# A token tile's load and LayerNorm statistics moved between the two feed-forward loops, and the result summed in place

### What is the reference?

```python
def attn(x):                               # a 16-state linear scan along the sequence
    delta = sigmoid(x @ W_t.T + b_t) * 0.99 + 0.01
    Bu = x @ W_b.T + b_b
    h = scan(exp(A * delta), Bu)           # h[t] = a[t] * h[t-1] + Bu[t]
    y = h @ W_c.T + b_c + x * D
    return y @ W_o.T + b_o

def ffn(x):                                # bitlinear: ternary weights times a scale per row
    h = bitlinear(x, w_fc) + gate * (x @ v.T @ fast_b.T @ u.T)
    r = maximum(h, 0.0)
    return bitlinear(r * r, w_proj)

x = x + attn(layernorm(x))                 # x: 16 x 2048 x 1024, f32
x = x + ffn(layernorm(x))
```

### What does the change do?

front1 is split after the reciprocal standard deviation. Its first part (squares, cast, statistics) is emitted between ffnA and ffnB of tile i; its second part, front1b (the normalization into xn32 and its bf16 copy), after back1 of tile i+1. ffnB sums in place in xn32 and the store reads xn32. The load of tile j+2 into x_s is emitted after the first residual of tile j, the last reader of x_s, and no longer waits for a store; front1b waits for the store of the tile that had its xn32 buffer.

```diff
@@ emit_front1
         blk.scalar(_rstd)
         rs = ctr["s_S"]
 
+        return rs
+
+    def emit_front1b(j, rs):
+        p = j % 2
+        src = x_s[:, p]
+
         def _mults(ve, j=j, rs=rs):
             wait(ve, "vector", "s_S", rs)
+            if j >= 2:
+                wait(ve, "vector", "s_out%d" % (j % 2), 16 * ((j - 2) // 2 + 1))
             ve.tensor_tensor(out=qA, in0=mA, in1=rstdA, op=ALU.mult)
@@ emit_back1
         blk.vector(_wo_stt)
         wo_stt_done[j] = run["wo_stt"] = ws = ctr["s_V"]
+
+        if j + 2 < nt:
+            def _pref(g, j=j, ws=ws):
+                wait(g, "gpsimd", "s_V", ws)
+                assert inc(g.dma_start(out=x_s[:, j % 2], in_=xin_ap(j + 2)),
+                           x_sem(j), 16) == xin_count(j + 2)
+            blk.gpsimd(_pref)
@@ emit_ffnB
                 wait(ve, "vector", "s_T", fbd[oc])
-                inc(ve.tensor_tensor(out=x_s[:, p, oc], in0=xn32[:, p, oc],
+                inc(ve.tensor_tensor(out=xn32[:, p, oc], in0=xn32[:, p, oc],
                                      in1=pb[b][:], op=ALU.add), "s_V")
         blk.vector(_final)
         final_done[i] = run["final"] = ctr["s_V"]
 
         def _outd(g, i=i, p=p):
             wait(g, "gpsimd", "s_V", final_done[i])
-            out_done[i] = inc(g.dma_start(out=yout_ap(i), in_=x_s[:, p]),
+            out_done[i] = inc(g.dma_start(out=yout_ap(i), in_=xn32[:, p]),
                               "s_out%d" % (i % 2), 16)
         blk.gpsimd(_outd)
-
-        if i + 2 < nt:
-            def _pref(g, i=i):
-                wait(g, "gpsimd", "s_out%d" % (i % 2), out_done[i])
-                assert inc(g.dma_start(out=x_s[:, i % 2], in_=xin_ap(i + 2)),
-                           x_sem(i), 16) == xin_count(i + 2)
-            blk.gpsimd(_pref)
@@ the order of emission
-    emit_front1(0)
+    emit_front1b(0, emit_front1(0))
     emit_front2(0)
     s2 = emit_back1(0)
     emit_back2(0, s2)
-    emit_front1(1)
+    emit_front1b(1, emit_front1(1))
     emit_front2(1)
 
     for i in range(nt):
         emit_ffnA(i)
+        rs1 = emit_front1(i + 2) if i + 2 < nt else None
         emit_ffnB(i)
-        if i + 2 < nt:
-            emit_front1(i + 2)
         if i + 1 < nt:
             s2 = emit_back1(i + 1)
         if i + 2 < nt:
+            emit_front1b(i + 2, rs1)
             emit_front2(i + 2)
         if i + 1 < nt:
             emit_back2(i + 1, s2)
```

### What does the profiler show before the change?

How to read it: one execution, slowest core, us unless ns; L and a number is a source line. 1 busy time by engine, 2 the same in 40 slices (tenths; PEclk the granted TensorE clock), 3 DMA queues, 4 the chain that set the end, 5 groups by cost and what they waited for, 6 DMA issues and landing times.

```text
span 2321.9 us, 14881 instructions; the slowest of 8 cores (2310.5 to 2321.9 us)
## 1 busy us (share of the span) xinstructions
PE 1366.9 (59%) x5768; PEld 614.4 (26%) x5768; DVE 921.0 (40%) x933; ACT 333.6 (14%) x392; POOL 27.0 (1%) x42
## 2 busy tenths in 40 slices
PE   2444544141893479446944595459545963498598
PEld 0111344010341134112421242124212421143243
DVE  1777778456212621263116311641164106512410
ACT  1111122001300031002100210021002200220120
POOL 0000000000000000000000000000000000000000
PEclk9666777565897789777977797679867986799799
DMA  5222374400224022501350135012601360035024
GB/s 113 109 109 109 114 212 127 163 0 0 92 108 163 0 88 94 181 0 73 109 181 0 54 109 199 0 38 108 217 0 36 101 215 11 18 109 199 15 95 145
DMA packets 73237, 221.44 MB, mean 95 GB/s; under 512 B 4512, under 2 KB 37280, under 8 KB 54720
## 3 DMA queue, kind: packets, MB, share of 16 engines
q1 hardware_dynamic: 60208, 167.79, 21.3%
q0 software_dynamic: 12960, 52.69, 6.5%
HBM read 189.28 MB, written 33.55 MB: 96 GB/s over the span
## 4 chain that ended last, share of the span: by engine, by line
PE 54%; DVE 28%; DMA 9%; ACT 5%; issue 3%; DVEq 0%; POOL 0%; POOLq 0%; ACTq 0%; SPq 0%
PE pb L872 19%; PE pb L921 19%; PE pb L750 6%; PE pb L318 3%; DMA x_s<-xT 3%; DMA yT<-x_s 3%; DVE xn L610 2%; PE pb L431 2%; DVE xn L600 2%; DVE cb L344 2%; DVE xnb L538 2%; DVE cb L345 1%; DMA woT_b<-woT 1%; DVE xnb L769 1%; PE pb L546 1%
## 5 line engine op out<-in xcount | busy, mean ns | idle before, releaser
L872 PE MATMUL pb<-xnb,wcmb_st 128*128 128x512 bf16 x2048 | 461.8, 389 | 186.6 <-DVE xnb L851 177.7
L921 PE MATMUL pb<-r2b,wproj_st 128*128 128x512 bf16 x2048 | 454.0, 385 | 27.9 <-DVE r2b L901 26.8
L872 PEld LDWEIGHTS pb<-xnb,wcmb_st 128*128 128x128 bf16 x2048 | 203.4, 100 | 445.0 <-issue 217.1
L921 PEld LDWEIGHTS pb<-r2b,wproj_st 128*128 128x128 bf16 x2048 | 201.5, 99 | 280.4 <-issue 49.0
L901 DVE TENSOR_TENSOR r2b<-r2b 128x4096 bf16<-128x4096 bf16 x32 | 73.4, 2293 | 411.8 <-ACT r2b L893 411.8
L938 DVE TENSOR_TENSOR x_s<-xn,pb 128x512 f32<-128x512 f32 x64 | 44.0, 688 | 419.6 <-PE pb L921 419.6
L893 ACT ACTIVATE r2b<-pb 128x512 bf16<-128x512 f32 x256 | 153.1, 598 | 277.2 <-PE pb L872 277.1
L546 PE MATMUL pb<-xb,ones_b 128*128 128x512 bf16 x64 | 28.3, 622 | 233.0 <-DVE xb L539 233.0
L750 PE MATMUL pb<-yb,woT_b 128*128 128x512 bf16 x512 | 130.0, 421 | 12.9 <-DVE yb L731 12.9
L708 PE MATMUL pb<-hbt,wcT_b 16*128 16x512 bf16 x64 | 29.0, 548 | 177.0 <-DVE yb L731 155.5
L578 ACT ACT_TABLE_LOAD x8 | 10.3, 1283 | 662.4 <-DVE statA L572 662.4
(11 more groups left out here) (109 smaller groups left out, 1180.1 us busy)
## 6 DMA issues: line engine op xcount, KB each, us to landing
wcmb_st<-wcmb_sc SPq DMA_DIRECT2D x64, 1024.0 KB, 5.9
wproj_st<-wproj_sc SPq DMA_DIRECT2D x64, 1024.0 KB, 6.0
x_s<-xT POOLq DMA_DIRECT2D x8, 2048.0 KB, 8.5
yT<-x_s POOLq DMA_DIRECT2D x8, 2048.0 KB, 10.3
wsl<-wfcT SPq DMA_DIRECT2D x4, 2048.0 KB, 8.5
wslB<-wfcT SPq DMA_DIRECT2D x4, 2048.0 KB, 8.2
wcmb_sc<-wr POOLq DMA_DIRECT2D x8, 1024.0 KB, 4.2
wsl<-wprojT SPq DMA_DIRECT2D x4, 2048.0 KB, 9.7
```

Of the source, the lines that this page charges most:

```text
L872: i2 = te.matmul(pb[b][:], wcmb_st[:, hs % 2, dc, (hc % 4) * 128:(hc % 4 + 1) * 128], xnb[:, p, dc], start=(dc == 0), stop=(dc == DCH - 1))
L921: i2 = te.matmul(pb[b][:], wproj_st[:, oc % 2, kc, :], r2b[:, kc], start=(kc == 0), stop=(kc == hch - 1))
```

### What were the times without the change?

| what | value |
|---|---|
| time, median of 3 runs | 2322.62 us (2322.43 to 2324.76) |
| the profiled execution's own time | 2323.47 us |
| its span on the slowest core (core 7) | 2321.9 us |
| spans of the 8 cores | 2310.5 to 2321.9 us |
| TensorE matmul busy | 1366.9 us (59%) |
| VectorE busy | 921.0 us (40%) |
| ScalarE busy | 333.6 us (14%) |
| chain that ended last | PE 54%, DVE 28%, DMA 9%, ACT 5%, issue 3% |

### Did it help?

Run time went down by 5.8%.

| what | before | after |
|---|---|---|
| time, median | 2322.62 us (2320.69 to 2324.97) | 2187.86 us (2185.79 to 2191.4) |
| ratio, 95% interval | | 0.9421 (0.9411 to 0.9432) |
| span of the slowest core in the profile | 2321.9 us | 2184.1 us (core 4) |

135 us less, against a forecast of 2187 us. Executions in which the cores of a die were held at a lower clock are left out of every comparison here: one of eight of the kernel before, none of eight after, and in the experiments one of four, seven of ten and two of four, in their order; whether a denser kernel meets them more often was not tested.

A forecast was written before the change was run, and what follows sets the result against it. The prediction took the serial chain of waits between feed-forward phases, where TensorE has little to do, as the bound. Per tile 40.5 - 12.3 - 5.5 = 22.7 us, six tiles 136 us, so 2187 us, 2168 to 2208 us.

The forecast's parts named there:

- The store, the load, the statistics and their arithmetic leave the bridge, 40.5 us a tile.: Between two feed-forward phases: store, load, squares, cast, statistics matmuls and arithmetic up to L597 go, 40.5 us less per tile.
- A stop of 12.3 us appears between the two weight loops of a tile.: Between loops L872 and L921: squares and cast, 6.8 us, and 16 statistics matmuls, about 5.5 us, add 12.3 us.
- The statistics matmuls and the scan's input matmuls cost 5.5 us each.: Statistics matmuls between the weight loops, about 5.5 us; matmuls of L630 and L633, no longer hidden under L769, +5.5 us.
- The normalization cancels, and the store is hidden.: Normalization moves behind L769 and L771 but stays in the bridge, net nothing; the store runs beside the output projection.
- The rival: the stop lowers TensorE's clock for the whole second loop.: At L921: the new 12 us gap halves TensorE's speed, 332 us more, about 2519 us; chance of slower 0.03.
- The sum was 22.7 us a tile: Net saving per tile over bridge and weight loops: 40.5 - 12.3 - 5.5 = 22.7 us; six tiles give 136 us.

### Why was the prediction right?

The main cause is the load that no longer waits for a store. Before, a tile's result was summed into the buffer that the next but one tile had to be loaded into, so the store, the load and only then the next work stood in series behind the last matmul. VectorE's wait for that load was 140.1 us in seven waits before and 20.0 us in one after, 120.1 us less; the whole change gained 135 us. With the sum in place and the early load alone, and everything else where it was, the kernel took 2204 to 2220 us, 0.951 of the time before, against 0.942 for the whole change.

The prediction looked at the bridge, the stretch from a tile's last output add to the next tile's first weight matmul. Step by step:

- *The store, the load, the statistics and their arithmetic leave the bridge, 40.5 us a tile.* Right. With the 5.5 us of the scan's input matmuls that come back into it, the bridge was to be 35.0 us shorter; in the trace one went from 118.7 to 84.5 us, and the mean over eight cores and six tiles is 34.2 us less.
- *A stop of 12.3 us appears between the two weight loops of a tile.* Right: 0.25 us became 12.9 us, 12.6 us more. With the statistics matmuls moved behind the second of the eight output chunks of the second loop, so that their squares run beside matmuls, the kernel took 2127 to 2132 us: the stop was 55 to 61 us of the time.
- *The statistics matmuls and the scan's input matmuls cost 5.5 us each.* Slightly too small. The estimate took eight slow and eight fast matmuls. In the trace 12 to 14 of the 16 were slow: 3.57 us for the first eight, then 2.78 us to the end of the others, 6.3 us, 0.8 us more in each place.
- *The normalization cancels, and the store is hidden.* Right because it was put behind the projection. Ahead of it, VectorE waited 9.7 us a tile for the store, 58.0 us in all, and the kernel took 2210 us.
- *The rival: the stop lowers TensorE's clock for the whole second loop.* It didn't. The stop slowed only the statistics matmuls in front. After the change the granted clock of the second loops of the first six tiles was 1.00, the full 2.4 GHz, on all eight cores. Before it, 29 of these 48 loops had a mean of 0.97: after a pause of 3.34 us some eight matmuls near the loop's start ran at 1.2 GHz. The loops of a core took 459.4 us together before and 451.6 us after, so the stop came with a gain of 8 us where the rival saw a loss.

The sum was 22.7 us a tile, 136 us for six. The traces give 34.2 - 12.6 = 21.6 us, or 129 us, and the 8 us of the second loops, which the prediction put at nothing. That the median came within 1 us of the forecast is in part luck: 7 us too much in the sum and 8 us left out of it cancel. (The two profiled executions differ by 138 us, the medians by 135; the other stretches differ by 2 us or less.) Why the clock fell in some second loops and not in others isn't shown. The statistics matmuls now stand directly ahead of the loop, but with them inside it, and a pause of 3.4 us ahead of it again, 39 of 48 loops were also at full clock throughout.

What the prediction didn't say is how little the rearranged order brings. Taking statistics out of the bridge frees 20.5 us a tile; the stop gives back 12.6 us and the uncovered matmuls 6.3 us, so 1.6 us a tile, 10 us in all, should be left. Measured against the load alone it was about 20 us, with 9 to 31 us left open by the intervals of the two ratios (0.9411 to 0.9432 and 0.9473 to 0.9544). The traces say where it lies: between the profiles of the two kernels, mean of eight cores, bridges and stops together differ by 7 us and the second loops by another 7 us (458.8 against 451.6 us).

### What carries over to other kernels?

Ask of every buffer that is loaded again what its last reader is, and whether a result parked in it holds the load back: two transfers in series with the compute cost 20 us a tile here, while the DMA engines were busy only 13% of the stretch from the last add to the next tile's weight matmuls. When work is moved into a dense loop, put it behind the first chunks and not in front, so that the engine that prepares it works while the matmuls run; in front it stopped TensorE for 12.6 us a tile, behind the second chunk it cost the 3.45 us of its matmuls. A store that leaves the chain must have something to hide behind, and the next writer of its buffer belongs after that: with the normalization put ahead of the projection, 58.0 us of waits for the store came back. And look at more than one tile before a loop is called as fast as it was: the one read first took 55.4 us, the next 57.3 us.

### What did the hardware show?

The number of slow matmuls didn't follow the length of the pause before them. After 9.8 us without a matmul the 16 statistics matmuls of the kernel after took 3.57 and 2.98 us, eight and eight; after 28.1 us the same 16 of the kernel before took 3.54 and 1.90 us, as its timeline shows:

```profile
1211.74 3.54 PE L546 MATMUL pb<-xb,ones_b 128*128 128x512 bf16 x8 [28.09 <-DVE xb L539]
...
1215.11 1.90 PE L549 MATMUL pb<-xnb,ones_b 128*128 128x512 bf16 x8
```

A pause of 3.34 us ahead of the second weight loop of the kernel before left all of that loop fast in one tile (55.41 us, granted clock 1.00) and slowed some eight of its matmuls in the next (57.32 us, 0.97); there the loop began fast, and the slow matmuls came a little later. Slow matmuls start 0.43 us apart, at half the full clock (1.2 GHz of 2.4), and fast matmuls 0.216 us apart. The Trainium skill, page "TensorE: Matmul & The Clock Gate", section "Wait — 56ns, not 53.3ns?", gives 426.7 ns and 215.7 ns from start to start for this size at the two levels; the traces agree. The same page, section "HAM oscillation — how this bites in real kernels", describes a kernel whose waits between short bursts of matmuls make each burst begin at the low clock; the bridge here does the same with longer pauses. In the kernel after, the scan's input matmuls behind 20.6 us without a matmul, and the first weight loop behind 28 us, begin slow in every one of the six tiles; the second LayerNorm's statistics matmuls, directly behind the scan's, are fast (1.9 us for eight).
